# Spherical conversion in eight pieces inside stage A's programs, cross products on GpSimd

**Profiler page.** The page is one execution under the profiler, slowest core; times in us unless marked ns, Lnnn a source line. Parts: engine busy times, 40 slices in busy tenths (PEclk is TensorE's granted clock), DMA queues, the critical chain, the costliest instruction groups (busy, mean ns, idle before and its releaser), DMA issues. The chain is left out here.

```text
span 5825.8 us, 167066 instructions
## 1 busy us (share of the span) xinstructions
PE 4613.9 (79%) x62610; PEld 2686.8 (46%) x63182; DVE 5315.0 (91%) x7589; ACT 3901.7 (67%) x9258; POOL 2479.7 (43%) x3044
## 2 busy tenths in 40 slices
PE   6888888888888888888888888830185799999999
PEld 2444444444444444444444444420032666666666
DVE  7999999999999999999999999947898988888887
ACT  3777777777777777777777777753434666766766
POOL 3566666666667666666666666630000000000000
PEclk7999999999999999999999999965598899999999
DMA  0010001000100001000100010000000000000000
GB/s 30 16 31 17 16 17 31 16 17 17 31 17 16 17 20 27 17 16 17 31 16 17 17 31 16 9 5 0 0 0 0 30 26 30 26 32 30 26 30 26
DMA packets 135652, 114.61 MB, mean 20 GB/s; under 512 B 105328, under 2 KB 105840, under 8 KB 134640
## 3 DMA queue, kind: packets, MB, share of 16 engines
q1 hardware_dynamic: 134768, 102.73, 6.0%
HBM read 69.16 MB, written 33.55 MB: 18 GB/s over the span
## 5 line engine op out<-in xcount | busy, mean ns | idle before, releaser
L559 ACT ACTIVATE ohT<-oh_ps 128x512 bf16<-128x512 f32 x1920 | 1149.4, 614 | 439.9 <-PE oh_ps L453 314.2
L802 DVE MAX8 vals<-pd_sb 128x8 f32<-128x1024 f32 x1024 | 1203.7, 1214 | 138.5 <-ACT pd_sb L559 121.5
L807 DVE FIND_INDEX8 idx<-vals,pd_sb 128x8 uint16<-128x1024 f32 x1024 | 1245.1, 1219 | 0.0
L474 PEld LDWEIGHTS g_ps<-tparts,ohT 128*128 128x128 bf16 x23040 | 847.5, 97 | 343.8 <-issue 81.3
L809 DVE MATCH_REPLACE8 pd_sb<-vals,pd_sb 128x1024 f32<-128x1024 f32 x768 | 928.7, 1209 | 0.0
L474 PE MATMUL g_ps<-tparts,ohT 128*128 128x24 bf16 x23040 | 866.8, 174 | 68.3 <-issue 31.2
L1881 PEld LDWEIGHTS e_a_ps<-planes,e_oh 120*128 120x128 bf16 x24576 | 687.9, 97 | 292.8 <-issue 212.2
L1652 ACT COPY e_at<-e_a_ps 128x512 f32<-128x512 f32 x512 | 542.5, 1059 | 350.5 <-PE e_a_ps L1881 344.6
L1881 PE MATMUL e_a_ps<-planes,e_oh 120*128 120x32 bf16 x24576 | 702.5, 178 | 75.9 <-DVE e_oh L1809 46.8
L378 PE MATMUL pd_ps<-ctx_s 128*128 128x512 f32 x1024 | 639.2, 709 | 68.3 <-ACT pd_sb L559 65.8
L453 PE MATMUL oh_ps<-bitsT,code 128*128 128x512 bf16 x1348 | 549.8, 412 | 162.8 <-ACT bitsT L716 120.8
(11 more groups left out here) (234 smaller groups left out, 6654.0 us busy)
## 6 DMA issues: line engine op xcount, KB each, us to landing
ctx_s<-in_ctx SPq DMA_DIRECT2D x32, 512.0 KB, 4.6
maskb<-in_mask_Bx1x_ff SPq DMA_DIRECT2D x32, 512.0 KB, 6.3
x_s<-in_x SPq DMA_DIRECT2D x32, 512.0 KB, 5.5
y_spill<-y_s SPq DMA_DIRECT2D x32, 512.0 KB, 3.0
e_y<-y_spill SPq DMA_DIRECT2D x32, 512.0 KB, 3.9
out<-e_o SPq DMA_DIRECT2D x64, 256.0 KB, 2.0
table<-in_ctx SPq DMA_DIRECT2D x96, 4.0 KB, 5.9
pd_sb<-in_shape_constants SPq DMA_DIRECT2D x1, 1024.0 KB, 5.2
```

The costliest lines, as they stand in the source:

```text
L474: m = nc.tensor.matmul(found_ps[gi % 2][:, k % GK, t, :], ohT[:, k % OHR, bass.ts(t, P)], tparts[:, par, part, :], start=(part == 0), stop ...
L559: return nc.scalar.activation(dst, src, func, scale=scale, bias=bias)
L802: nc.vector.max(vals[:, i, :], pd_sb[:, (t + i) % RING, :]).then_inc(topk_step, 1)
L807: found = nc.vector.max_index(idx16[:, par, t + i, 8 * r:8 * r + 8], vals[:, i, :], work)
```

**Starting point.**

- time, median of 3: 5834.69 us (5831.51 to 5837.89)
- profiled execution: 5827.65 us; span 5825.8 us
- busy share: TensorE, VectorE, ScalarE, GpSimd: 79%, 91%, 67%, 43%
- stage A: up to about 3863 us of the span
- conversion loop, then the sums of the planes: 3863 to 4190 us, 4190 to 4204 us
- GpSimd busy between 3900 and 4200 us: 0 us
- one piece of the last gather: ScalarE 2.77 + 0.55 us, GpSimd 3.1 us

**Task.**

```python
# chunked attention over ctx, residual, normalisation per row
out = chunk_attn(x, ctx, ctx, mask) + x
x = (out - mean(out, axis=2)) * rsqrt(var(out, axis=2) + 1e-5)
# 30 nearest neighbours of each of 1024 points (first three rows of ctx), 32 batches
idx = top_k(pairwise(ctx[:, :3]), 30)
rel = pts[idx] - pts                       # xr, yr, zr
sxy2 = xr*xr + yr*yr;  r2 = sxy2 + zr*zr
rho = sqrt(max(r2, 1e-20));  sxy = sqrt(max(sxy2, 1e-20))
theta = arctan2(where(r2 < 1e-20, 0, zr), where(r2 < 1e-20, 1, sxy))
phi = arctan2(where(sxy2 < 1e-20, 0, yr), where(sxy2 < 1e-20, 1, xr))
sph = stack([rho, theta, phi]);  feat = concat([sph, sph - mean(sph)])
h = lrelu(bn(feat @ W1.T)); h = lrelu(bn(h @ W2.T)); h = lrelu(bn(h @ W3.T))
att = softmax(h over the 30 neighbours)
return x + sum_k(x[idx] * att)
```

**Patch.** Stage B's conversion loop and the passes that summed the planes go. In their place each engine's program of stage A gets eight pieces of 960 columns (four batches each) at its end. The last gather's twelve pieces stand between them on ScalarE and GpSimd. The arctangent is taken of signed ratios with two corrections by sign bits, both ratios share one reciprocal of the product of their denominators, and GpSimd multiplies each numerator by the other denominator. The sums come from the accumulators of the operations that write the results. The weights are loaded at the start. In the loop of stage A TensorE issues the two mask matmuls of a tile's scores ahead of the two products.

```diff
 scores (TensorE, each tile of stage A)
                 for e in range(2):
-                    ch = 2 * (t % QT) + e
                     keys = minv[:, par, (2 * t + e) * CHUNK:(2 * t + e + 1) * CHUNK]
                     nc.tensor.matmul(s_ps[64 * e:64 * e + 64], negs[MASKS], ...)
-                    m = nc.tensor.matmul(s_ps[64 * e:64 * e + 64], qs[:, bass.ts(ch, CHUNK)], kz[:, t % 2, e],
+                for e in range(2):
+                    m = nc.tensor.matmul(s_ps[64 * e:64 * e + 64], qs[:, bass.ts(2 * (t % QT) + e, CHUNK)], kz[:, t % 2, e],
                                          start=False, stop=True)
 ScalarE, end of stage A
-            for q in range(QUADS):
-                bits(tail)
-                gather(B - 1, q, 0, K)
+            def squares_of(c):
+                act.wait_ge(g_done, (c + 1) * STRETCH_B * NG)
...
+                nc.scalar.activation(root_rows[c % 3][:, 0, :], plane(c, 0), ACT.Square).then_inc(sph_squared, 1)
+                nc.scalar.activation(xy_rows[c % 3], plane(c, 1), ACT.Square).then_inc(sph_squared, 1)
+                nc.scalar.activation(root_rows[c % 3][:, 1, :], plane(c, 2), ACT.Square).then_inc(sph_squared, 1)
...
+                nc.scalar.activation(phi_den[c % 2], plane(c, 0), ACT.Abs).then_inc(sph_squared, 1)
+            def roots(c):
...
+                nc.scalar.activation(theta_den[c % 2], root_rows[c % 3][:, 0, :], ACT.Sqrt).then_inc(sph_rooted, 1)
+                nc.scalar.activation(plane(c, 0), root_rows[c % 3][:, 1, :], ACT.Sqrt, accum_out=sums[:, 0, c:c + 1]).then_inc(sph_rooted, 1)
+            def angles(c):
+                act.wait_ge(sph_divided, (c + 1) * DIVIDED)
+                ratios = planes[:, 1:3, bass.ts(c, SW)]
+                nc.scalar.activation(ratios, ratios, ACT.Arctan).then_inc(sph_turned, 1)
+            piece(0); piece(1); squares_of(0); piece(2); piece(3); squares_of(1); roots(0)
+            pieces_in = ((4,), (5,), (6, 7), (8, 9), (10, 11))
+            for c in range(STRETCHES):
+                if c > 0: angles(c - 1)
+                if c + 1 < STRETCHES: roots(c + 1)
+                if c < len(pieces_in):
+                    for g in pieces_in[c]: piece(g)
+                if c + 2 < STRETCHES: squares_of(c + 2)
+            angles(STRETCHES - 1)
 VectorE, end of stage A (operations on 960 columns, ratios and floors on 2 x 960)
+            def sums_of(c):      # 6: xx += yy; sign of y; zz += xx; x < 0; max; sign of the turn
+            def turn_of(c):      # plane 1 += turn            (waits for angles(c))
+            def theta_of(c):     # masked plane 2, its sum
+            def phi_of(c):       # masked plane 1, its sum
+            def ratios_of(c):
...
+                nc.vector.tensor_tensor(den1, den1, den2, ALU.add).then_inc(sph_divided, 1)
+                if c > 0: turn_of(c - 1)
...
+                nc.vector.tensor_tensor(den2, den2, plane(c, 0), ALU.add).then_inc(sph_divided, 1)
+                if c > 0: theta_of(c - 1)
...
+                nc.vector.tensor_tensor(inverse_row, den1, den2, ALU.mult).then_inc(sph_divided, 1)
+                if c > 0: phi_of(c - 1)
+                dve.wait_ge(sph_divided, at + 3)
+                nc.vector.reciprocal(inverse_row, inverse_row).then_inc(sph_divided, 1)
+                dve.wait_ge(sph_divided, at + 4)
+                dve.wait_ge(sph_crossed, (c + 1) * CROSSED)
+                nc.vector.tensor_tensor(ratios, ratios, over.to_broadcast([P, 2, SW]), ALU.mult).then_inc(sph_divided, 1)
+            sums_of(0)
+            for c in range(STRETCHES):
+                if c + 1 < STRETCHES: sums_of(c + 1)
+                ratios_of(c)
+            turn_of(STRETCHES - 1); theta_of(STRETCHES - 1); phi_of(STRETCHES - 1)
 GpSimd, end of stage A
+            def cross(c):
+                pool.wait_ge(sph_divided, c * DIVIDED + 2)
+                nc.gpsimd.tensor_tensor(plane(c, 1), plane(c, 1), theta_den[c % 2], ALU.mult).then_inc(sph_crossed, 1)
+                nc.gpsimd.tensor_tensor(plane(c, 2), plane(c, 2), phi_den[c % 2], ALU.mult).then_inc(sph_crossed, 1)
+            # gathers 0-3, cross(0), 4, cross(1), 5, convert, cross(2), 6-7, cross(3), 8-9, cross(4), 10-11, cross(5..7)
 stage B
-                with act.Fori(0, CH) as c:           # conversion, four passes of 1920 columns
-                with dve.Fori(0, CH) as c:
-                    nc.scalar.activation(planes[:, i, :], planes[:, i, :], ACT.Identity,
-                                         accum_out=small["sum3"][:, i:i + 1]).then_inc(astep, 1)
-                v.tensor_reduce(small["sum3"][:, 2:3], planes[:, 2, :], AX.X, ALU.add).then_inc(vstep, 1)
+                v.tensor_reduce(S["sum3"][:], sums[:], AX.X, ALU.add).then_inc(sum_ready, 1)
```

More of the change, by code:

```diff
@@ L31 @@
 TINY = 1e-20
+BELOW_TINY = float(np.nextafter(np.float32(TINY), np.float32(0.0)))
 TILES = T // P
@@ L53 @@
 SLOPE = 0.2
-DEN_FLOOR = 1e-11
+STRETCHES = 8
+SW = N // STRETCHES
 _at = {}
@@ L135, in build, with stage_a @@
         last_bn = held("last_bn", [P, 2])
-        stage_a(nc, x, ctx, mask, w_in, b_in, w_out, b_out, consts, y_dram, cst, con, planes, idx_all, stats_all)
-        stage_b(nc, con, planes, last_bn, w1, g1, b1, w2, g2, b2, w3, g3, b3)
+        sums = held("sums", [P, 3, STRETCHES])
+        wts = dict(w1b=held("w1b", [P, 6, 2, 3]), gb1=held("gb1", [P, 2, 6]), w2b=held("w2b", [P, 3, 6]),
+                   gb2=held("gb2", [P, 2, 3]), w3b=held("w3b", [P, 3]), gb3=held("gb3", [P, 2]))
+        weights = (w1, g1, b1, w2, g2, b2, w3, g3, b3)
+        stage_a(nc, x, ctx, mask, w_in, b_in, w_out, b_out, consts, y_dram, cst, con, planes, idx_all, stats_all,
+                sums, wts, weights)
+        stage_b(nc, con, planes, sums, last_bn, wts)
         stage_e(nc, con, planes, idx_all, stats_all, last_bn, y_dram, out)
-def stage_a(nc, x, ctx, mask, w_in, b_in, w_out, b_out, consts, y_dram, cst, con, planes, idx_all, stats_all):
+def stage_a(nc, x, ctx, mask, w_in, b_in, w_out, b_out, consts, y_dram, cst, con, planes, idx_all, stats_all, sums, wts, weights):
     OHR = 3
@@ L249, in stage_a @@
         g_done = sem("g_done")
+        weights_landed = sem("weights_landed")
+        sph_squared = sem("sph_squared")
+        sph_summed = sem("sph_summed")
+        sph_rooted = sem("sph_rooted")
+        sph_divided = sem("sph_divided")
+        sph_turned = sem("sph_turned")
+        sph_masked = sem("sph_masked")
+        sph_crossed = sem("sph_crossed")
         code_in = pd_sb[:].rearrange("p r t -> p (r t)")[:, 0:NCODE]
@@ L271, in stage_a, with plane @@
         SETUPS = 12
+        STRETCH_B = B // STRETCHES
+        SUMMED, DIVIDED, CROSSED, MASKED = 6, 5, 2, 3
+        inverse_row = pd_sb[:, 3, 0:SW]
+        xy_rows = sq[:, 0:SW], x_s[:, 0:SW], pd_sb[:, 0, 0:SW]
+        root_rows = (kz[:].rearrange("p a e h k -> p (a e h k)").rearrange("p (r w) -> p r w", r=2)[:, :, 0:SW],
+                     ctx_s[:, :, 0:SW], pd_sb[:, 1:3, 0:SW])
+        phi_den = (vz[:].rearrange("p c o -> p (c o)")[:, 0:SW], maskb[:, 0, 0:SW])
+        theta_den = (sS[:].rearrange("p a h k -> p (a h k)")[:, 0:SW], maskb[:, 1, 0:SW])
+        def plane(c, i):
+            return planes[:, i, bass.ts(c, SW)]
         def batches(eng, emit):
@@ L308, in _, with spread @@
             load_mask(0, 0)
+            def spread(ap, n):
+                return ap.rearrange("(o n) -> o n", o=1).to_broadcast([P, n])
+            w1, g1, b1, w2, g2, b2, w3, g3, b3 = weights
+            sp.dma_start(wts["w1b"][:].rearrange("p a b c -> p (a b c)"), spread(w1.rearrange("a b -> (a b)"), 36)).then_inc(weights_landed, 16)
+            sp.dma_start(wts["w2b"][:].rearrange("p a b -> p (a b)"), spread(w2.rearrange("a b -> (a b)"), 18)).then_inc(weights_landed, 16)
+            sp.dma_start(wts["w3b"][:], spread(w3.rearrange("a b -> (a b)"), 3)).then_inc(weights_landed, 16)
+            for tile, gb, n in (("gb1", (g1, b1), 6), ("gb2", (g2, b2), 3), ("gb3", (g3, b3), 1)):
+                for i in range(2):
+                    at = bass.ts(i, n)
+                    sp.dma_start(wts[tile][:].rearrange("p a b -> p (a b)")[:, at] if n > 1 else wts[tile][:, i:i + 1],
+                                 spread(gb[i], n)).then_inc(weights_landed, 16)
             def emit(b, j, par, first, last):
@@ L329, in _ @@
             sp.wait_ge(y_stored, 16 * B)
+            sp.wait_ge(weights_landed, 9 * 16)
         @block.tensor
@@ L729, in _, with piece @@
             rows(tail, B - 1, 1)
-            for q in range(QUADS):
-                bits(tail)
-                gather(B - 1, q, 0, K)
+            def piece(g):
+                q, k = divmod(g * GK, K)
+                if k == 0:
+                    bits(tail)
+                gather(B - 1, q, k, k + GK)
+            def squares_of(c):
+                act.wait_ge(g_done, (c + 1) * STRETCH_B * NG)
+                if c >= 3:
+                    act.wait_ge(sph_masked, (c - 2) * MASKED)
+                elif c == 2:
```

(160 more changed lines are left out.)

**Estimate beforehand.** The prediction took the conversion after stage A as serial and VectorE as bounding stage A: stage B's wait ends at 4008 in place of 4204, so 5834.7 - 196 = 5639, put at 5640 us, range 5620 to 5668.

**Effect.** Faster: a run takes 4.6% less time than it did.

The changed kernel takes 5565.28 us (median of 4, 5560.74 to 5568.79), the kernel before 5834.48 us beside it: a ratio of 0.9538, 95% interval 0.9521 to 0.9555, 269 us less. The forecast was 5640 with a range down to 5620. The profiled execution took 5560.74 us, its span is 5558.9 us.

A forecast was written before the change was run, and what follows sets the result against it.

The forecast's parts named there:

- 196 us for the first part: Conversion moved into stage A: first stage B work after the sums at 4008 in place of 4204 us, 196 us less.
- In the loop of stage A VectorE is 98% busy, so the new order of the score matmuls moves little.: Stage A's loop: VectorE, 98% busy, sets the pace, so reordering TensorE's score matmuls was given no gain.
- a risk of 0.8 us more a tile: Stage A: reordered mask matmuls might delay each of 256 tiles by 0.8 us, about 5845 us; slower given chance 0.02.
- The stage is serial, VectorE is free at 3819, the old passes and sums go.: After stage A: VectorE waits 44 us, then four passes take 327 us, sums and hand-overs 13; new work starts at 3819.
- A piece costs 21 us, GpSimd's products hide; 189 us in all.: Conversion: 21 us of VectorE per 960-column piece; GpSimd's two products, 1.8 us each, hide; ends at 3996 before stalls.
- 10 were allowed for all stalls: Conversion: ScalarE stalls in pieces carrying gathers, and VectorE beside a busy GpSimd, add some 10 us.
- ScalarE stays just under VectorE; first ratios at 3838.: Conversion: ScalarE needs 19 us a piece against VectorE's 21; four gather pieces first put the first ratios at about 3838.

**Why the prediction was wrong.**

**The main cause.** The forecast was 5640 us and the kernel took 5565. The change makes the kernel 269 us faster by two parts. The conversion within stage A, with the old order of the score matmuls, made it 181 us faster (5649.4 us); the new order of the score matmuls, put alone into the kernel before, made it 83 us faster (5747.6). The scores of a tile come in two halves, each from a mask matmul and a product that adds to it, and the change puts both masks ahead of both products. The forecast had 196 us for the first part and nothing for the second; with the first alone the time would have been within its range of 5620 to 5668 us.

**The failed step: "In the loop of stage A VectorE is 98% busy, so the new order of the score matmuls moves little."** The term put at nothing measured 83 us. The 98% is true of 100 us late in stage A and not of the loop: from 500 to 3500 us VectorE was busy 2896 of 3000 us, 96.5%, and 81.6 us of the rest were its wait for distances, which TensorE makes. Even 2% of the stage's 3800 us would have been 76 us, and 3.5% are 133: not little. The forecast also took the new order for a mere change of sequence, or a risk of 0.8 us more a tile. In fact it takes work away from TensorE: the two masks, and then the two products, of a tile write different halves of the 128 score rows, and as neighbours of the same kind they ran at the same time. The scores of one tile went from 2.73 us to 1.41, for 256 tiles. With it the wait for distances fell to 4.6 us between 500 and 3500 us, and VectorE was busy for 99.1% of them. With only the products as neighbours the kernel before became 51 us faster, with only the masks 34 us. The exact sharing is open: TensorE's saving is three to one for the products, the gains are not.

The Trainium skill, "TensorE: Matmul & The Clock Gate", Why this matters for your kernels, says that matmuls with few output rows whose outputs lie in distinct column groups run concurrently; the trace agrees for neighbours of the same kind (four product records in 1.08 us). The Trainium skill, "TensorEngine Tiling (Array Packing)", Key Properties, says that a change of the tiling mode, and not of the tile alone, drains TensorE. A mask uses 32 x 64 of the array and a product 128 x 64, and in the old order a mask of the second half began 1.01 us behind the start of the first half's product (a record of 1.07 us), so that the two hardly overlapped: the trace agrees. Masks and products also differ in type, bf16 and float32, and no run parts the two reasons.

**"The stage is serial, VectorE is free at 3819, the old passes and sums go."** Right: VectorE's first new operation starts 0.1 us behind the start of the last row statistics, and the 385.4 us from there to the end of the sums became 202.3.

**"A piece costs 21 us, GpSimd's products hide; 189 us in all."** Half right. VectorE's durations held where it ran undisturbed: 1.15 us for 960 columns (1.1 forecast), 6.15 for the reciprocal (6.0), 2.16 for the ratios (2.2). GpSimd's product was forecast at 1.8 us and took 2.2 beside the reciprocal and 3.1 beside VectorE's operations on two tensors. The period of a piece was 24.6 us (reciprocals at 3772.75 and 3797.39), because the two GpSimd products started one step earlier than the reciprocal and held up two VectorE operations, 3.15 us each in place of 1.15. Over seven pieces that is 28 us; 10 were allowed for all stalls. Smaller terms came out 4 to 5 us below the forecast (the pieces' other work, and the first ratios), and the whole came to 202.3 in place of 189. With the products started so that only the reciprocal ran beside them, the conversion took 184.2 us; with them on VectorE itself, 195.0. So as placed the products were not free, they cost more than VectorE would have spent.

The Trainium skill, "GPSIMD Engine Reference", Key points, says that GpSimd shares its access to SBUF with VectorE and contends with VectorE instructions that have two SBUF inputs or run in a two-port mode. The traces agree: two-tensor operations went from 1.15 to 3.15 us, and the reciprocal with its one input stayed at 6.15.

**"ScalarE stays just under VectorE; first ratios at 3838."** Right as far as the waits tell. In all of the conversion VectorE waited for ScalarE three times, 0.29, 0.80 and 1.87 us, the last for the last arctangent; ScalarE's operation on one plane took 1.0 us and not 0.8. The work on the first ratios began 16.9 us behind the row statistics, where 19 were forecast.

**The sum, mended.** With the two parts as the runs measured them alone, 5834.5 - 83 (order) - 181 (conversion) is 5570 us, against 5565 measured.

**What to carry to other kernels.**

Read the idle share of a nearly full engine over its whole stage, and turn it into microseconds, before calling an edit on its suppliers harmless; and look in the diff for small edits of order beside the one that is announced. Matmuls of equal shape and type that write different column halves are worth putting next to each other: here that halved the time of four. A long GpSimd product of two tensors cost VectorE nothing beside the reciprocal and 2 us beside each operation on two tensors, so its start must be tied to the right instruction: one step too early cost 18 of 202 us here.

**What the runs showed of the hardware.**

A VectorE and a GpSimd operation on two SBUF tensors, at the same time, took 3.15 and 3.1 us. VectorE's took 1.15 with GpSimd idle, and GpSimd's 2.2 beside the reciprocal: together they took nearly the sum of both, as if by turns, one whole operation at a time, so that running them side by side gained next to nothing. That fits what VectorE's two-tensor operations took beside the gather pieces, whose GpSimd operations are shorter: 1.25 to 1.38 us. Tensor-scalar operations with one tensor were held up too (0.65 to 1.59 us beside a gather piece), the reciprocal was not.

Two float32 products of 128 x 64 x 512 for different halves of the 128 output rows took 1.08 us as neighbours, where one took 1.07; two bf16 masks of 32 x 64 x 512 took the 0.40 us of one.

The same code of stage A, with the new order, ended its row statistics at 3727.0, 3733.5, 3735.1 and 3738.9 us in four kernels. The difference lies in the wait for distances that is left: from 500 to 3500 us it was 4.6, 11.5, 11.7 and 16.6 us. Why that wait differs stays open.
